# Low half of one plane made in place by GpSimd instead of moved by DMA, and two planes' transfers split

## What was changed

The low halves of A1 and A2 go to h_odd by separate pairs of DMAs. The low half of A3 is no longer moved by DMA: behind its subtraction into h_even, GpSimd subtracts twice more, from h and the high half, straight into the two partition halves of h_odd. GpSimd waits for each of these before it goes on, and TensorE's low step of A3 waits for them. TensorE takes the low step of A1 ahead of the high step of A3.

```diff
--- before.py
+++ after.py
@@ -230,6 +230,7 @@
         hi_by_act = sem("hi_by_act")
         lo_ready = strip_sems("lo_ready")
         lo_shifted = plane_sems("lo_shifted")
+        lo_in_place = sem("lo_in_place")
         part_done = [sem("part_done_a"), sem("part_done_b")]
         chan_done = [sem("chan_done_a"), sem("chan_done_b")]
         total_done = sem("total_done")
@@ -256,7 +257,8 @@
         N_PARAM_DMA = 4
 
 
-        LOW_GROUPS = (((0,), (1, 2), (3,)), ((0,), (1,), (2,), (3,)))
+        LOW_GROUPS = (((0,), (1,), (2,)), ((0,), (1,), (2,), (3,)))
+        MADE_IN_PLACE = (A, 3)
 
         WARM_UP = 14
         TAP_BLOCKS = [(q, row) for q in range(4) for row in range(2) if 0 <= row + 2 - q < 3]
@@ -378,6 +380,18 @@
                 high, low = (h_even[:, g, part, h_slots(s), 2:2 + W] for part in range(2))
                 pool.wait_ge(hi_ready[s], nth(it, g))
                 pool.tensor_tensor(low, h_plane(s, g), high, ALU.subtract).then_inc(lo_ready[s], 1)
+
+            def low_in_place(it):
+
+                s, g = MADE_IN_PLACE
+                a, e = H_CUT[s], H_CUT[s + 1]
+                pool.wait_ge(lo_ready[s], nth(it, g))
+                pool.tensor_tensor(h_odd[64:128, g, 1, a:e, 2:2 + W], h[0:64, g, a:e, :],
+                                   h_even[0:64, g, 0, a:e, 2:2 + W], ALU.subtract).then_inc(lo_in_place, 1)
+                pool.wait_ge(lo_in_place, 2 * it + 1)
+                pool.tensor_tensor(h_odd[0:64, g, 1, a + 1:e + 1, 2:2 + W], h[64:128, g, a:e, :],
+                                   h_even[64:128, g, 0, a:e, 2:2 + W], ALU.subtract).then_inc(lo_in_place, 1)
+                pool.wait_ge(lo_in_place, 2 * it + 2)
 
             for it in range(N_ITER):
                 xseed_step(it, A, 0)
@@ -400,6 +414,8 @@
                     for s in range(STRIPS):
                         for g in range(GROUPS):
                             low_part(it, s, g)
+                            if (s, g) == MADE_IN_PLACE:
+                                low_in_place(it)
 
         @block.tensor
         def _(pe):
@@ -440,7 +456,11 @@
 
             def transposed_low(it, s, g):
                 if it > 0:
-                    pe.wait_ge(lo_shifted[s][low_group(s, g)[0]], it * SHIFT_DMA)
+                    if (s, g) == MADE_IN_PLACE:
+                        pe.wait_ge(lo_ready[s], nth(it - 1, g))
+                        pe.wait_ge(lo_in_place, 2 * it)
+                    else:
+                        pe.wait_ge(lo_shifted[s][low_group(s, g)[0]], it * SHIFT_DMA)
                 transposed_steps(it, s, g, range(HIGH_STEPS, len(TRANSPOSED_STEPS))).then_inc(recon_done[s], 1)
 
             def transposed_first(s, g):
@@ -538,8 +558,8 @@
                     transposed_high(it, A, 1)
                     transposed_low(it, A, 0)
                     transposed_high(it, A, 2)
+                    transposed_low(it, A, 1)
                     transposed_high(it, A, 3)
-                    transposed_low(it, A, 1)
                     transposed_low(it, A, 2)
                     transposed_low(it, A, 3)
                     for g in range(GROUPS):
```

## What the kernel has to compute

```python
def nnmf_conv2d(x, weight, n_iterations=25, padding=1, groups=4):
    w = jnp.abs(weight)
    w = w / (w.sum(axis=(1, 2, 3), keepdims=True) + EPS)
    x = x / (x.sum(axis=1, keepdims=True) + EPS)
    h0 = jnp.full((N, O, H, W), 1.0 / O, dtype=x.dtype)      # 8, 96, 56, 56
    def body(i, h):
        recon = conv_transpose2d(h, w, padding, groups)
        ratio = x / (recon + EPS)
        h = h * conv2d(ratio, w, padding, groups)
        return h / (h.sum(axis=1, keepdims=True) + EPS)
    return lax.fori_loop(0, n_iterations, body, h0)

x_norm = layernorm_cf(x, ln1_w, ln1_b)
x = x + nnmf_conv2d(jax.nn.relu(x_norm), w_nnmf)
xl = jnp.transpose(x, (0, 2, 3, 1))
h = layernorm_last(xl, ln2_w, ln2_b)
h = jax.nn.gelu(h @ w1 + b1, approximate=False) @ w2 + b2
return jnp.transpose(xl + h, (0, 3, 1, 2))
```

## The kernel as it stood

| | before |
|---|---|
| time, median of 3 runs (lowest to highest) | 915.53 us (912.54 to 917.45) |
| profiled execution: its time, span of its slowest core | 916.28 us, 914.5 us |
| spans of the 8 cores | 904.4 to 914.5 us |
| busy on the slowest core: TensorE matmul, VectorE, ScalarE, GpSimd | 863.6, 684.2, 565.0, 486.9 us |
| chain that ended last: TensorE, DMA, VectorE, GpSimd | 65%, 11%, 8%, 7% |
| from 437.9 to 474.5 us (one iteration, 36.60 us): TensorE, GpSimd busy | 35.84, 23.56 us |

### Profiler output for the unedited kernel

How to read it: one execution, slowest core, us unless ns; L and a number is a source line. 1 busy time by engine, 2 the same in 40 slices (tenths; PEclk the granted TensorE clock), 3 DMA queues, 4 the chain that set the end, 5 groups by cost and what they waited for, 6 DMA issues and landing times.

```text
span 914.5 us, 17058 instructions; the slowest of 8 cores (904.4 to 914.5 us)
## 1 busy us (share of the span) xinstructions
PE 863.6 (94%) x6536; PEld 422.3 (46%) x6536; DVE 684.2 (75%) x1328; ACT 565.0 (62%) x1064; POOL 486.9 (53%) x512
## 2 busy tenths in 40 slices
PE   7879999999999999999999999999999999999688
PEld 3425445544544544454454455445445444544234
DVE  5868778877977887797687778779778777877631
ACT  2737567666756765675585677567568566756252
POOL 2137556655755655675575566557557556655000
PEclk9989999999999999999999999999999999999799
DMA  4032113212211321221131122122113112212142
GB/s 114 6 100 65 39 43 74 48 42 57 65 41 42 73 47 43 57 62 38 47 73 38 40 69 52 39 56 64 38 45 73 43 38 66 55 40 51 70 152 77
DMA packets 57857, 52.11 MB, mean 57 GB/s; under 512 B 15440, under 2 KB 57520, under 8 KB 57648
## 3 DMA queue, kind: packets, MB, share of 16 engines
q1 hardware_dynamic: 51552, 48.31, 21.5%
q10 hardware_dynamic: 6224, 2.71, 1.2%
HBM read 6.63 MB, written 4.42 MB: 12 GB/s over the span
## 4 chain that ended last, share of the span: by engine, by line
PE 65%; DMA 11%; DVE 8%; POOL 7%; ACT 5%; issue 2%; SPq 2%; DVEq 0%; POOLq 0%
PE ps L469 35%; PE ps L428 21%; DMA h_odd<-h_even 8%; POOL h_even L380 4%; PE ps L414 3%; PE ps L478 2%; DVE h L932 2%; DVE h L915 2%; POOL usum L375 1%; POOL xseed L364 1%; DVE ps L929 1%; SPq L309 1%; DVE ps L928 1%; PE ps L590 1%; DMA xn<-in_x_shifted_dram 1%
## 5 line engine op out<-in xcount | busy, mean ns | idle before, releaser
L469 PE MATMUL ps<-r_even,wt_c 128*64 128x392 f32 x1200 | 407.8, 495 | 6.1 <-ACT r_odd L678 3.7
L469 PE MATMUL ps<-r_odd,wt_c 128*64 128x392 f32 x1200 | 408.0, 495 | 0.0
L428 PE MATMUL ps<-h_odd,wt_t 128*64 128x392 f16 (+1 forms) x1728 | 323.0, 345 | 16.2 <-DMA h_odd<-h_even 16.1
L428 PE MATMUL ps<-h_even,wt_t 128*64 128x392 f16 (+1 forms) x1728 | 323.0, 345 | 0.0
L364 POOL TENSOR_TENSOR xseed<-xn,seed 128x392 f32<-128x392 f32 (+1 forms) x200 | 214.7, 1090 | 107.9 <-ACT seed L668 97.4
L469 PEld LDWEIGHTS ps<-r_even,wt_c 128*64 128x64 f32 x1200 | 163.0, 137 | 207.3 <-issue 190.7
L428 PEld LDWEIGHTS ps<-h_odd,wt_t 128*64 128x64 f16 x1728 | 185.1, 109 | 147.3 <-DMA h_odd<-h_even 29.9
L380 POOL TENSOR_TENSOR h_even<-h,h_even 128x392 f16<-128x392 f32 x192 | 167.7, 889 | 62.2 <-ACT h_even L688 61.6
L915 DVE TENSOR_TENSOR h<-h,ps 128x392 f32<-128x392 f32 x192 | 105.3, 559 | 110.7 <-PE ps L469 110.1
L428 PEld LDWEIGHTS ps<-h_even,wt_t 128*64 128x64 f16 x1728 | 185.4, 109 | 1.0
L469 PEld LDWEIGHTS ps<-r_odd,wt_c 128*64 128x64 f32 x1200 | 163.3, 137 | 20.8 <-issue 20.8
(11 more groups left out here) (80 smaller groups left out, 582.0 us busy)
## 6 DMA issues: line engine op xcount, KB each, us to landing
h_odd<-h_even SPq DMA_DIRECT2D x288, 52.5 KB, 2.0
r_odd<-r_even SPq DMA_DIRECT2D x100, 101.5 KB, 2.1
r_odd<-r_even SPq DMA_DIRECT2D x100, 87.0 KB, 2.2
h_odd<-h_even SPq DMA_DIRECT2D x48, 105.0 KB, 2.3
x_res<-in_x_phases_dram SPq DMA_DIRECT2D x1, 1568.0 KB, 7.1
y_scratch<-h SPq DMA_DIRECT2D x2, 784.0 KB, 7.7
n_scratch<-xn SPq DMA_DIRECT2D x2, 784.0 KB, 5.2
m_n<-n_scratch SPq DMA_DIRECT2D x8, 147.0 KB
```

The lines of the kernel that those rows point to most:

```text
L428: last = pe.matmul(dst[tile:tile + 64], wt_t[:, w_part, g, kx, :, :] .rearrange("p a b -> p (a b)"), src[:, g, h_part, a:e, col:col + W], ...
L469: last = pe.matmul(dst[tile:tile + 64], wt_c[:, g, kx, :, :].rearrange("p a b -> p (a b)"), src[:, g, a:e, kx:kx + W], start=kx == 0, stop ...
```

## Forecast, written ahead of the run

TensorE was taken as the bound, its 16.1 us wait for DMAs into h_odd the most to gain. The stall moving from A1 to B0 left 24 x 0.05 = 1 us, giving 914 us, 903 to 926.

## Timing with the edit

New time over old: 1.0355, so slower.

The changed kernel takes 948.52 us (945.7 to 963.55) against 915.61 us; the ratio is 1.0355, with a 95% interval of 1.0319 to 1.0391. By that ratio it is slower by 32.5 us, or 1.35 us for each of the 24 iterations that split h. One of its runs (963.55 us) and three of those further down fell into a slower state, in which cores of one die show a lower granted clock (0.953 and 0.958 in this one, 0.982 to 0.995 on the other cores); the ratios leave such runs out, and those of the experiments are to the kernel before as it ran beside them, 911.81 to 915.14 us. The prediction was 914 us, 903 to 926.

What follows compares the result with a forecast made beforehand.

Steps and rivals of the forecast that it cites:

- the slower rival: Half-height subtractions of about 1.1 us stretch VectorE's 0.27 us copies; B0 lands 0.45 us later, 925 us; slower had chance 0.27.
- main sum: GpSimd's added subtractions delay B0's transfers to TensorE; the stall moves from A1 to B0, leaving 24 x 0.05 = 1 us.
- GpSimd's subtractions cost 0.88 us each: On GpSimd behind plane 3's subtraction: two more of about 0.88 us each, so B0 ends near 464.65 instead of 464.04.
- the transfer wait is handed on and nearly nothing gained: TensorE's stall for DMAs into h_odd, 16.1 us in all, moves from A1 to B0; about 0.05 us an iteration is left.
- strip A's wait: TensorE's 0.71 us stall ahead of A1 should nearly vanish, letting strip B start some 0.8 us sooner.
- the 2.0 us that the forecast took for a pair: On the DMA queue: a pair of transfers into h_odd lands 2.0 us after its second issue.
- the 0.05 and 1 us that it states: What is left after the stall moves to B0: about 0.05 us an iteration, 1 us over 24 iterations.
- a pair of transfers for each plane shortens the wait: A1's low half, with its own pair issued about 0.5 us earlier, should nearly end TensorE's 0.71 us stall.

## Review

### Why the prediction was wrong

**The main cause.** The change makes the kernel 3.55% slower (948.5 us against 915.6) because the two subtractions that GpSimd gets fill gaps in which VectorE used to copy the high half of strip B's planes into h_odd, and a copy of VectorE that starts beside a running instruction of GpSimd lasts until just behind its end. A copy alone takes 0.27 us; in one iteration of the changed kernel the copies of B1 to B3 that meet GpSimd take 0.81 to 1.15 us and end about 0.13 us after one of its instructions. The largest part, 1.58 us, comes from the two copies of B3: they no longer fall into a gap of GpSimd but, 1.04 us later, on work that it does in both kernels. Over the whole trace 185 of the 288 copies are held up so, 96 before. VectorE's way from B0's first copy to the first ratio of the iteration (what it writes to r_even) grew from 5.59 to 8.20 us. Two runs show it from both sides. The kernel before with only the two subtractions added, into a tile that nothing reads, took 944.4 us (ratio 1.0334). The changed kernel with its copies written as a maximum over one element, 0.56 us each whatever GpSimd did, took 919.7 us, and the kernel before with such copies 919.5 us.

The Trainium skill, page "SBUF — State Buffer", section "Who interferes with whom", states that VectorE copies in a two-port mode and GpSimd instructions share a port pair, that the one which starts first has it for its whole instruction while the other blocks, and that on trn2 a reduction of VectorE never contends. The traces agree for copies that start second: they end just behind GpSimd's instructions, and 288 one-element reductions lay between 554 and 560 ns. The other order costs little where it was read: a subtraction of GpSimd that started 0.02 us behind a copy took 0.96 us instead of 0.88. Which port mode the copies ran in is not in the trace.

**The step that failed.** The prediction summed only the path from GpSimd through the queue's transfers to TensorE's low steps. It named the stretching of the 0.27 us copies, but only in the slower rival, joined to slower subtractions and priced by strip B's low half landing 0.45 us later, at 925 us. In its main sum the copies cost nothing. The copies, which move the high half, do not act there. They stand in VectorE's fixed order ahead of the first ratios, so their cost goes through the ratios, ScalarE's copy of r_odd and the first convolution. The room on that path could have been read off one iteration of the trace of before:

```profile
471.88 0.58 ACT L678 ACTIVATE r_odd<-r_even 64x448 f32<-64x448 f32 x1
...
473.15 0.49 PE L469 MATMUL ps<-r_even,wt_c 128*64 128x392 f32 x1
```

ScalarE's copy of r_odd was complete at 472.46, 0.69 us before the first convolution began, and VectorE had waited 0.49 us for GpSimd ahead of the ratio that this copy reads. So VectorE had 1.18 us of room there. Its way grew by 2.61 us in the changed kernel, which leaves 2.61 - 0.69 - 0.49 = 1.43 us. Measured were, in one iteration, a new wait of TensorE of 1.01 us for r_odd and one of 0.17 us for a copy, and an iteration of 33.85 instead of 32.27 us; over the whole run it is 1.35 us an iteration. The error was to treat VectorE, busy for 75% of the span, as off the path.

The whole runs agree with such a room. The copies of an iteration take 5.40 us together in the kernel before, 7.80 us in the changed one, 7.67 us with the two subtractions alone added, and 6.67 us when they are written as a maximum, in either kernel. Of the 2.40, 2.27 and 1.27 us that this adds, the time shows 1.35, 1.27 and 0.27 to 0.29 us an iteration, so that about 1.0 us was absorbed each time.

**That GpSimd's subtractions cost 0.88 us each: right.** They took 0.87 us, and strip B's first low half moved about as forecast: the time from the start of A3's subtraction to the end of B0's went from 3.02 to 3.72 us, by 0.70 us where 0.61 had been forecast.

**That the transfer wait is handed on and nearly nothing gained: right in sum, wrong in detail.** TensorE's wait for transfers into h_odd went from 16.1 to 15.9 us. The forecast had strip A's wait vanish and B0's take its place. Half of it stayed: ahead of strip A's steps TensorE waited 7.8 us (15.4 before), ahead of strip B's 8.1 us (0.7 before), so that the agreement of the sums is in part luck. In one iteration read, 0.42 us of it lay ahead of A2's low step, whose second transfer was issued at 477.57 and awaited until 480.82, well over the 2.0 us that the forecast took for a pair. The forecast's own figures (strip B's first low half in place at 467.2 us, wanted at 467.33 before) leave 0.13 us an iteration, or 3 us, and not the 0.05 and 1 us that it states; beside the 32.5 us this changes nothing.

**That a pair of transfers for each plane shortens the wait: not by itself.** With the split and TensorE's new order alone, and A3 still moved by DMA, the wait grew to 22.1 us and the time to 918.4 us (ratio 1.0055). Most transfers take about 0.6 us to issue, and the last pair of strip A comes one pair later. In the changed kernel A3's transfers are gone, and the wait is 15.9 us. The split apart from the new order was not run, so the 0.55% belongs to both.

### What to carry to other kernels

Before work is moved to GpSimd, look at which VectorE instructions of the kernel have two durations (here 0.27 and 0.83 us in one group: a minimum of 270 ns under a median of 549): here those were the ones that GpSimd's instructions held up, and filling GpSimd's gaps took the number of copies held up from 96 to 185 of 288. Then follow VectorE's order, not the moved data, to the next thing that another engine waits for, and compare the added time with the slack there. What meets GpSimd afterwards need not be what stood in the filled gap: a delay can push later copies onto work that was there before. An idle stretch of GpSimd is not free where VectorE's copies run in it.

### What was not expected of the hardware

A one-element reduction as a copy costs 0.56 us for 64x392 f16, twice the 0.27 us of an undisturbed copy but less than the 0.81 to 1.15 us of one that meets GpSimd, and did not vary by more than 6 ns in 288 instructions beside a busy GpSimd. The slow copies are not slowed in proportion: each of them ends about 0.13 us after a GpSimd instruction, less than the 0.27 us that a copy takes by itself. And two copies that started about 0.09 us before the recorded end of a GpSimd instruction (at 465.69 us before, at 481.48 after) still took 0.27 us. Whether a part of the copy runs ahead of that end, or GpSimd's recorded ends are late, these traces don't show.
